# Change of expert in the graph layers: when the next weights are split, and six of twelve products placed behind the turn of the gathered rows

## The diff under test

VectorE no longer waits for GpSimd's step (`index_set`) before it splits the low part of the next `w1`. `weigh_means` takes a half: two of the four chunks, six products. In the first layer-2 tile of experts 0 to 2, TensorE does six means products, then `turn_rows`, then the other six. Elsewhere both halves follow each other. The products, their number and their order of accumulation are as before.

```diff
@@ VectorE
                     if e < GX - 1:
-                        dve.wait_ge(index_set, 2 * e + 4)
                         split_low(dve, st, ly, w1, 4 * e + 4)
                     over_tiles(dve, e, tile)
@@ TensorE
-                def weigh_means(u):
-                    t = u % TT
-                    product(pe, ps_f[:, u % 2, :], lambda a, i: meanT[:, a, i, t * P:(t + 1) * P],
-                            lambda a, i: w1[:, a, i, :], DC, True, False, skip_group_check=True)
+                def weigh_means(u, half):
+                    t, base = u % TT, half * DC // 2
+                    product(pe, ps_f[:, u % 2, :], lambda a, i: meanT[:, a, base + i, t * P:(t + 1) * P],
+                            lambda a, i: w1[:, a, base + i, :], DC // 2, half == 0, False, skip_group_check=True)
...
                         if e == 0 or t > 0:
-                            weigh_means(u)
+                            weigh_means(u, 0)
+                            weigh_means(u, 1)
...
                                 pe.wait_ge(ly.w_ready, 4 * e + 5)
-                                weigh_means((e + 1) * TT)
+                                weigh_means((e + 1) * TT, 0)
                             turn_rows()
+                            if e < GX - 1:
+                                weigh_means((e + 1) * TT, 1)
```

## What the kernel has to compute

```python
def sage_conv(h, W_l, b_l, W_r):
    aggr = jax.ops.segment_sum(h[src], dst, num_segments=n) * inv_deg
    return aggr @ W_l + b_l + h @ W_r
for e in range(NUM_EXPERTS):          # 4
    h = x
    for l in range(LAYERS):           # 2
        h = jax.nn.relu(sage_conv(h, Wl[e, l], bl[e, l], Wr[e, l]))
    expert_outs.append(h)
expert_outputs = jnp.stack(expert_outs, axis=1)
sel = jnp.take_along_axis(expert_outputs, top_i[:, :, None], axis=1)
out = jnp.sum(sel * top_v[:, :, None], axis=1)
```

## Baseline

| | before |
|---|---|
| median of 3 runs | 1150.71 us |
| lowest, highest | 1149.81, 1155.86 us |
| the profiled execution: its time, its span | 1146.19, 1144.5 us |
| mean granted clock of TensorE in it | 0.945 |
| TensorE matmul (PE) busy | 986.0 us, 86% |
| VectorE (DVE) busy | 625.2 us, 55% |
| ScalarE (ACT) busy | 511.8 us, 45% |
| GpSimd (POOL) busy | 200.0 us, 17% |

### One profiled run, no edit

One profiled execution on the slowest core, in us unless ns is written; L12 is line 12 of the kernel. 1 busy time (PEld: TensorE's weight loads), 2 busy tenths in 40 slices (PEclk: granted clock), 3 DMA queues, 4 the chain that ended last, 5 costly groups with the idle time before them and its releaser, 6 DMA issues. The chain is left out here.

```text
span 1144.5 us, 18451 instructions
## 1 busy us (share of the span) xinstructions
PE 986.0 (86%) x5424; PEld 773.4 (68%) x5425; DVE 625.2 (55%) x1520; ACT 511.8 (45%) x993; POOL 200.0 (17%) x257
## 2 busy tenths in 40 slices
PE   2899874799999999998298989989998999865998
PEld 1335644679898888887176768868886887652654
DVE  7787857656667675674565633333243324227445
ACT  6976422565657565664042233233333333223543
POOL 3000001222223232222000023013302320232000
PEclk9999996899999999999689999989999999887999
DMA  3003174896778899582221244434523442245211
GB/s 124 1 2 129 74 260 151 282 318 194 223 233 294 301 296 330 178 268 43 83 74 65 82 158 120 120 122 118 119 84 132 126 110 83 57 102 223 108 59 56
DMA packets 73943, 168.93 MB, mean 148 GB/s; under 512 B 8017, under 2 KB 8417, under 8 KB 73377
## 3 DMA queue, kind: packets, MB, share of 16 engines
q1 hardware_dynamic: 60032, 132.09, 32.6%
q0 software_dynamic: 12704, 34.06, 12.9%
q10 hardware_dynamic: 1152, 2.10, 0.5%
HBM read 137.99 MB, written 30.24 MB: 147 GB/s over the span
## 5 line engine op out<-in xcount | busy, mean ns | idle before, releaser
L1089 PEld LDWEIGHTS ps_h<-rowsT,w_sb 128*128 128x128 f32 x1536 | 176.8, 194 | 3.5 <-issue 1.4
L1089 PE MATMUL ps_h<-rowsT,w_sb 128*128 128x128 f32 x1536 | 177.1, 277 | 1.0 <-ACT rowsT L1109 1.0
L117 PE MATMUL ps_y<-w_hl,hT_hl 128*128 128x512 f32 x576 | 149.4, 415 | 16.8 <-DVE hT_hl L1199 16.3
L117 PEld LDWEIGHTS ps_y<-w_hl,hT_hl 128*128 128x128 f32 x576 | 110.7, 197 | 48.5 <-DVE hT_hl L1199 23.6
L117 PE MATMUL ps_f<-w_hl,meanT 128*128 128x512 f32 x384 | 101.6, 418 | 13.9 <-DVE w_hl L1300 11.4
L117 PEld LDWEIGHTS ps_f<-w_hl,meanT 128*128 128x128 f32 x384 | 77.6, 204 | 32.0 <-issue 15.3
L117 PE MATMUL ps_f<-w_hl,xnT 128*128 128x512 f32 x384 | 92.4, 390 | 0.0
L1162 DVE TENSOR_TENSOR w_hl<-w_sb,w_hl 128x1024 fp32r<-128x1024 f32 x64 | 75.4, 1220 | 18.4 <-ACT w_hl L1115 18.4
L117 PEld LDWEIGHTS ps_f<-w_hl,xnT 128*128 128x128 f32 x384 | 72.1, 188 | 15.1
L1133 ACT ACTIVATE hT<-ps_h,b1T 128x128 f32<-128x128 f32 x192 | 54.4, 365 | 52.7 <-PE ps_h L1089 52.4
L1716 ACT ACTIVATE h<-h 128x512 f32<-128x512 f32 x32 | 20.2, 632 | 123.6 <-DVE h L1822 123.6
(11 more groups left out here) (390 smaller groups left out, 1616.3 us busy)
## 6 DMA issues: line engine op xcount, KB each, us to landing
w_sb<-in_L_ffn_w SPq DMA_DIRECT2D x16, 2048.0 KB, 9.3
w_sb<-in_L_ffn_w SPq DMA_DIRECT2D x32, 1024.0 KB, 11.2
h_dram<-h SPq DMA_DIRECT2D x32, 257.0 KB, 2.9
x<-in_L_gnn_Wl SPq DMA_DIRECT2D x8, 1024.0 KB, 5.4
x<-in_L_gnn_Wr SPq DMA_DIRECT2D x8, 1024.0 KB, 5.2
f_sb<-in_L_ffn_f SPq DMA_DIRECT2D x2, 4096.0 KB, 14.1
count_dram<-count_rows SPq DMA_DIRECT2D x8, 512.0 KB, 2.6
affine<-in_L_ffn_b SPq DMA_DIRECT2D x16, 256.0 KB, 8.7
```

The lines of the kernel that those rows point to most:

```text
L117: ins = pe.matmul(ps, left(a, i), right(b, i), start=start and u == 0, stop=stop and u == len(terms) - 1, **kw)
L1089: ins = pe.matmul(ps_h[:, f, :], w1_sb[:, b, c, f * P:(f + 1) * P], rowsT[:, c, :], start=c == 0, stop=c == DC - 1)
```

## On the chip

Run time went down by 0.78%.

| | before | after |
|---|---|---|
| median | 1151.18 us (8 runs) | 1143.22 us (8 runs) |
| lowest, highest | 1149.45, 1156.56 us | 1139.74, 1148.15 us |
| ratio, 95% interval | | 0.9922 [0.9899, 0.9945] |
| the profiled execution: span | 1144.5 us | 1140.8 us |
| mean granted clock of TensorE in it | 0.945 | 0.947 |

The change makes the kernel faster by 0.8%, about 9 us by the ratio, between 6.3 and 11.6 us. The two profiled spans differ by less, 3.7 us, because the profiled execution of the kernel after reached the first change of expert 3.69 us later (675.73 against 672.04 us); up to there both kernels do the same work in the same order. So the comparison needs a common starting point: the start of ScalarE's high part of the next weights, `w_hl<-x`, at each change. The table gives the time from there to the first product with `hT`.

What follows compares the result with a forecast made beforehand. TensorE was taken to bound the stage, idle 11.4 us for VectorE's low part; 1.7 to 2.5 us per change, 5 to 7.5 us for three, nothing at the fourth expert, taken as 5.2 us: 1145.5 us, between 1141 and 1151.

Steps and rivals of the forecast that it cites:

- The low part comes 1.35 us earlier: At a change of expert, without its wait VectorE starts the low part sooner; first means product about 1.35 us earlier, near 676.4.
- The gather's issue lasts until just after the split, so the rows land 1.35 us earlier: Gather of h_rows starts no earlier, but its issue ends just after VectorE's split, 1.35 us earlier; rows expected near 679.5.
- A new wait for the rows of 0.8 to 1.7 us: On TensorE, the first six products end at 677.8 to 678.7, then it waits for the rows until 679.5.
- The other six products cover the split of hT, whose wait of 1.41 us goes: On TensorE after the 0.6 us turn, the other six products run during the split of hT, removing its 1.41 us wait.
- 1.7 to 2.5 us per change: First product with hT starts at 681.6 to 682.5 instead of 684.17; 5 to 7.5 us for three changes.
- six products 1.45 to 2.3 us: Time allowed on TensorE for each half of the means products; twelve took 4.58 us there and 2.88 us elsewhere.
- The tiles behind keep it: The tiles after each change are bound by TensorE and should keep most of the 5 to 7.5 us gain.
- The discount to 5.2 us: Total gain taken for the kernel, from 5 to 7.5 us at three changes, with the tiles behind keeping most.
- The strongest way to the other side, earlier split and issue in each other's way: Rows land no earlier, new wait keeps the clock low longer; three changes lose about 2 us each, 1157 us; slower 0.05.

## Afterwards

### Why the time fell, and what the prediction had right and wrong

At each of the three changes of expert the next expert's weights `w1` are split into two parts: ScalarE writes the high part, VectorE then the low part, and TensorE needs both for twelve products. Beside this GpSimd gathers the rows of layer 1; TensorE turns them, ScalarE and VectorE split the turned rows (`hT`), and TensorE goes on with the product with `hT`. The time from the start of ScalarE's high part to that product measures a change. The forecast was 1145.5 us, between 1141 and 1151.

**The main cause.** The kernel went from 1151.18 to 1143.22 us (0.9922 [0.9899, 0.9945]) because VectorE no longer waits with the low part of the next weights. With that wait alone taken out, and the order of the products left as it was, the kernel took 1143.68 us, 0.9947 [0.9919, 0.9975], and the three changes of expert, from the start of ScalarE's high part to the first product with the turned rows, took 30.82 us instead of 36.77: 5.95 of the 6.69 us that the whole change wins there. With the new order alone it was 1.40 us, of which 0.59 us were left at the next tile, and in time 0.9975 [0.9955, 0.9995]. The two ratios multiply to that of the whole change, so the times by themselves would also allow the order some 3 us; against it speak the traces and the pair of kernels with the idle time filled, below. Some 2 us between the 6.7 us seen at the changes in the traces and the 9 us of the ratio are not placed; the interval of the ratio begins at 6.3 us.

The wait worked in two ways.

- *The chain.* VectorE begins 1.33 us earlier at the first change and 1.0 us at the others, and the gather's issue, which ends 0.85 to 0.89 us behind the split in both kernels, ends earlier too. The rows arrive 7.4 to 7.5 us behind the start of the high part instead of 8.4 to 8.8, 3.45 us earlier in sum. From there to the product with `hT` the turn and the two parts of the split take 2.1 us, and where the clock stays up nothing else decides.
- *The clock.* Behind an idle time of 3.6 to 4.0 us TensorE's granted clock fell from 2.4 to 1.2 GHz, and twelve products took 4.6 to 5.5 us instead of 2.9. With the same idle time filled with matmuls whose results are thrown away, and VectorE waiting as ever, they took 3.0 us, and the three changes 31.94 instead of 36.77 us. Behind the 2.7 us that are left after the change the clock stayed up at two changes and fell at the third. The rest of the gain at the changes, 3.24 us, comes from here. With the wait alone taken out, the clock fell at two changes and stayed up at one; with one execution of each, the traces do not show whether the order of the products makes a fall more or less likely. The Trainium skill, "TensorE: Matmul & The Clock Gate", section "Part 1: The HAM clock gate", says that TensorE's clock is halved when the engine has been idle, and, of the rise back to the full clock, that its point varies because what the chip observes runs free of the kernel. The fall behind the idle time agrees; that it varies too is shown by the rows alone: waits of 2.67 us, and of 2.70 us, ended with either clock.

Point by point:

- *The low part comes 1.35 us earlier.* Right at the first change, from which it was worked out: 1.33 us. At the other two it was 0.98 and 1.03 us.
- *The gather's issue lasts until just after the split, so the rows land 1.35 us earlier.* Right: 1.31 us at the first change, about 1.0 and 1.2 us at the others. With the split left out the issue took 0.98 to 1.02 instead of 2.98 to 3.01 us, which shows that it is the split that holds it.
- *A new wait for the rows of 0.8 to 1.7 us.* Right at two changes, 1.54 and 1.47 us; 0.71 us at the third, where the first six products took 2.40 us at the fallen clock.
- *The other six products cover the split of hT, whose wait of 1.41 us goes.* The wait went, and it was worth nothing. This step of the prediction failed: it counted as a gain what only changed its place. At the second change the kernel with the wait alone taken out, which still waits 1.41 us for `hT`, began that product at 9.54 us and the whole change at 9.53. With the idle time filled so that the clock stays up in both, the new order and the old one began the product with `hT` at 9.54 us each at the second change, and both kernels had a ratio of 0.9947. The rows' landing, the turn and the split follow each other either way; products can stand in one gap or in the other.
- *1.7 to 2.5 us per change.* Measured 2.54, 3.29 and 0.86 us. The first, for which it was worked out, is met at its upper edge. The sum, 6.69 us, lies in the 5 to 7.5 us that were forecast, but partly by luck: one change lies well above and one well below, since the clock goes one way or the other. The forecast allowed six products 1.45 to 2.3 us; at the third change they took 2.40 and 2.91 us. The second change won most because its products had been the slowest, 5.46 us.
- *The tiles behind keep it.* Right: 6.43 of 6.69 us are left at the next tile. The discount to 5.2 us was not needed: by the ratio the kernel won 9 us, and 6.3 us at the lower end of the interval. The median of 1143.22 us lies 2.3 us below the 1145.5 forecast and inside the range, and the chance for "within 0.5%" (0.51) was set above that for "faster" (0.44), on the wrong side.
- *The strongest way to the other side, earlier split and issue in each other's way.* It did not come. The split still delays the issue, but it ends earlier, and the rows with it.

### What to carry to other kernels

When a wait between two engines goes, follow the chain to the last thing that lands, here a gather, and ask what the engine in the middle does meanwhile: here the products stood in a gap either way, and moving half of them from one gap to the next gained nothing. An idle time of TensorE costs twice when the clock falls behind it: cuts of 1.4 and 1.0 us in it brought 2.54 and 3.29 us where the clock then stayed up, and one of 1.0 us brought 0.86 us where it fell all the same. A test with throwaway matmuls tells the two costs apart. And compare two traces from a common instruction, since here the spans differed by 3.7 us and the changed stretches by 6.7 us.

### What the runs showed of the hardware that was not expected

A VectorE subtraction of two SBUF tensors (128x2048 fp32, 2.29 us) holds up the issue of a GpSimd gather that starts beside it: 2.98 to 3.02 us when the two start together, 1.49 to 2.27 us when the gather starts 0.9 to 1.7 us later, 0.98 to 1.02 us with no subtraction. Its end stood 0.85 to 0.90 us behind the end of the subtraction at all three changes of all seven kernels that do it, whenever the gather began. The Trainium skill, "SBUF — State Buffer", section "Who interferes with whom", says that a VectorE instruction with two SBUF inputs contends with a GpSimd instruction that reads SBUF; this gather reads its indices there, so the rows agree. The same section says that a `tensor_tensor` was not seen to stall a DMA, where it speaks of those that GpSimd issues; for this indirect gather the measurement differs, and it decides.

The wait that was taken out did not keep the two apart either. GpSimd's step stands behind the gather in its program, on an instruction of its own that does nothing else, but it was given before the gather's recorded start: VectorE's split began 0.16 to 0.17 us ahead of the gather at all three changes of the kernel before.

Once, in the kernel with the new order and the filled idle time, the rows came 3.19 us behind the end of the issue, where it was 2.3 to 2.5 us at every other change. What held that transfer up stays open.
